# A fused cross-attention and mixture-of-experts block: the expert tail in another order, with GpSimd doing one expert's last step and the last two experts done by halves

## The chip, the cores and the metric

One core of a Trainium2 chip runs the whole kernel. Its engines work side by side and meet at semaphores: TensorE (matmuls and transposes, into PSUM), VectorE, ScalarE, GpSimd and SyncE, which here only issues transfers. The metric is the device time of the core in microseconds (us); less is better.

## The reference

Two layers with residuals, on 2 x 1024 tokens of width 256. The first is cross-attention to 77 context rows. The second is attention over the pair of tokens at the same position, a layer norm, a router that sends every token to one of 8 experts with room for 256 tokens each, and another layer norm:

```python
h = jnp.einsum('ecd,edf->ecf', disp, w1) + b1[:, None, :]
y = (jnp.einsum('ecf,efd->ecd', h, w2) + b2[:, None, :]).reshape(E * cap, D)
out = jnp.where(keep[:, None], gate_val[:, None] * y[jnp.minimum(slot, E * cap - 1)], 0.0)
...
y1 = _ln(x + _mha(x, ...), ln1_g, ln1_b)
y2 = _ln(y1 + _moe(y1, wg, w1, b1, w2, b2), ln2_g, ln2_b)
return y2
```

No nonlinearity stands between w1 and w2. The kernel therefore multiplies the two weights of an expert into one 256 x 256 matrix, and the two biases into one row.

## The kernel before

All semaphores, and the order of the instructions on each engine, are written out by hand.

**Main part (to about 170 us).** Eight tiles of 2 x 128 tokens go through attention, router and layer norm. TensorE fills its gaps with the weight products of the experts: `w12_units` (L895) does 16 units per expert, each a 128 x 128 by 128 x 256 product over one of 8 row blocks of the hidden width, and every unit shows as two matmul instructions. `UNITS` says how many units go into which gap; the last gap holds all 16 units of expert 7. `b12_sums(e)` (L906) sums b1 times w2 into PSUM for the bias of an expert, `b12_add(e)` (L650) on VectorE adds it to b2 in `b12p`. A token's row (its normalized value, the residual and two words) is scattered by GpSimd to its slot in `slot_rows` in HBM, by `scatter` (L300).

**The expert tail.** For each expert e from 0 to 7 these steps run, each on its own engine:

- SP loads its 256 rows (L230 to L240), in order of experts; for expert 0 in two transfers, the normalized values (L235, semaphore `s_xe[0]`) ahead of the rest (L236, `s_xe0`). Ahead of expert 3's load SP waits for the last bias sums (`s_bp`), behind it stands the last base store.
- TensorE transposes the rows, `slots_transposed(e)` (L1051 to L1060, 4 instructions), into one of three banks. It multiplies by the expert's matrix (L1069, 8 instructions, with the transposes of the next expert in between) on top of the bias product `bias(e)` (L975 to L988, 2 instructions), which is issued two experts ahead: experts 0 and 1 before the tail, then e + 2 behind product e. Five banks rotate, so from expert 5 on a bias product waits for `s_z`, the sums of the expert that used the bank.
- ScalarE copies the transposes to SBUF, `xeT_copy(e)` (L490, recorded on L383). It takes the square root of the variance, `z_deviation(e)` (L494), and normalizes, `z_norm(e)` (L444, two instructions on L448). Its loop does deviation e, copy e + 3, normalization e (L502 to L506).
- VectorE adds gate times result to the token, `expert_sum(e)` (L739, two instructions on L746), with `minus_mean_rstd(e - 1)` (L772) between the two; then statistics (L756), variance (L762), and for the expert before the layer norm's gain `gained` (L777) and the kept residual `expert_out` (L782), both over 512 columns. The reciprocal of the deviation (L767) opens the next turn. Only expert 7 has its gain and output in two halves, `last_out` (L784).
- GpSimd scatters an expert's rows to the output, two indirect transfers of 128 rows (L363 to L373), once the rows are ready (`s_zo`).

In the head of the tail, TensorE's order is: 16 units of expert 7, `slots_transposed(0)`, `b12_sums(7)`, product 0.

Of the kernel before, what the change touches and what calls it, by code (L numbers as in the profile page):

```python
# [29 lines left out]


UNITS = [(0, 0, 0), (4, 6, 2), (4, 6, 2), (4, 4, 4), (4, 6, 2), (4, 6, 2), (4, 6, 2), (4, 4, 4), (4, 8, 4), (8, 4, 16)]

def block_kernel(nc, x_tok, x_fm, wx, ctx_fm, ctx_nat, mask, win, wnat, wo, cols, rows_in, b1t, w12in, b2, cst_in, out, xdisp):
    with ExitStack() as ctx:
# [134 lines left out]
        def bc(t):  # L173
            return t.unsqueeze(1).broadcast_to([P, L, D])

        block = ctx.enter_context(nc.Block())

        @block.sync
        def _(sp):
            sp.dma_start(wx_sb[:, :, :], wx).then_inc(s_wx, 16)  # L180
            sp.dma_start(x_ft[:, 0], x_fm[:, 0]).then_inc(s_xf[0], 16)
            sp.dma_start(x_sb[:, 0], x_tok[:, 0]).then_inc(s_xt[0], 16)
            sp.wait_ge(s_xf[0], 16)
            sp.dma_start(wn_sb, wnat).then_inc(s_wn, 16)
            sp.dma_start(win_sb[:, :, 0:D], win[:, :, 0:D]).then_inc(s_win, 16)
            sp.dma_start(win_sb[:, :, W_V2:W_END], win[:, :, D:]).then_inc(s_win, 16)
            sp.dma_start(x_ft[:, 1], x_fm[:, 1]).then_inc(s_xf[1], 16)
            sp.dma_start(x_sb[:, 1], x_tok[:, 1]).then_inc(s_xt[1], 16)
            sp.dma_start(wo_sb[:, :, 0:D], wo).then_inc(s_wo, 16)
            sp.dma_start(rows[:, :, :].rearrange("p r d -> p (r d)"), rows_in.partition_broadcast(P)).then_inc(s_rows, 16)  # L190
            sp.dma_start(x_ft[:, 2:4], x_fm[:, 2:4]).then_inc(s_xf[2], 16)
            sp.dma_start(x_sb[:, 2:4], x_tok[:, 2:4]).then_inc(s_xt[2], 16)
            sp.wait_ge(s_win, 32)
            sp.dma_start(ring[:, 0].rearrange("p w t d -> p (w t d)"), w12in[0]).then_inc(s_w[0], 16)
            sp.dma_start(b1c[:, :, :].rearrange("p t e -> p (t e)"), b1t).then_inc(s_b1, 16)
            sp.wait_ge(s_zb, 1)
            sp.dma_start(b12p[0:32, :, :].rearrange("p e d -> p (e d)"), b2.partition_broadcast(32)).then_inc(s_b2, 16)
            sp.wait_ge(s_rows, 16)
            sp.dma_start(ring[:, 1].rearrange("p w t d -> p (w t d)"), w12in[1]).then_inc(s_w[1], 16)
            sp.wait_ge(s_w[0], 16)  # L200
            sp.dma_start(x_ft[:, 4:NJ], x_fm[:, 4:NJ]).then_inc(s_xf[3], 16)
            sp.dma_start(x_sb[:, 4:NJ], x_tok[:, 4:NJ]).then_inc(s_xt[3], 16)
            sp.wait_ge(s_zero, 1)
            sp.wait_ge(s_w[1], 16)
            for e in range(E):
                sp.dma_start(xdisp[e * CAP:(e + 1) * CAP].rearrange("(p r) d -> p (r d)", p=P), zero).then_inc(s_zd, 16)

            def load_w(e):
                sp.wait_ge(s_w12p, e - 1)
                sp.wait_ge(s_bp, e - 1)  # L210
                sp.dma_start(ring[:, e % 2].rearrange("p w t d -> p (w t d)"), w12in[e]).then_inc(s_w[e % 2], 16)

            def store_base(j):
                sp.wait_ge(s_based, j + 1)
                sp.dma_start(out_t[:, :, j], x_sb[:, j]).then_inc(s_bst, 16)

            load_w(2)
            load_w(3)
            store_base(0)
            store_base(1)  # L220
            load_w(4)
            store_base(2)
            load_w(5)
            store_base(3)
            store_base(4)
            load_w(6)
            store_base(5)
            load_w(7)
            store_base(6)
            sp.wait_ge(s_scat, 16 * T)  # L230
            for e in range(E):
                if e == 3:
                    sp.wait_ge(s_bp, E)
                if e == 0:
                    sp.dma_start(slots[:, e, :, 0:D], xe_rows[:, e, :, 0:D]).then_inc(s_xe[e], 16)  # L235
                    sp.dma_start(slots[:, e, :, D:DW], xe_rows[:, e, :, D:DW]).then_inc(s_xe0, 16)  # L236
                else:
                    sp.dma_start(slots[:, e], xe_rows[:, e]).then_inc(s_xe[e], 16)
                if e == 3:
                    store_base(7)  # L240
            sp.wait_ge(s_out, 16 * 2 * E)

        @block.gpsimd
        def _(pool):
# [75 lines left out]
            for k in range(NJ + 3):  # L320
# [38 lines left out]
                if 2 <= k < NJ + 2:  # L359
                    rstd("b", k - 2)  # L360
                    minus_mean(k - 2)

            for e in range(E):  # L363
                pool.wait_ge(s_zo, e + 1)
                if e == 0:
                    pool.wait_ge(s_bst, 16 * NJ)
                for s in range(2):
                    c = (e * 2 + s) * D
                    if e == E - 1 and s:
                        pool.wait_ge(s_zo, E + 1)  # L370
                    pool.indirect_dma_start(out=out_rows, out_offset=bass.IndirectOffsetOnAxis(ap=slots_i[:, e, s, TOK:TOK + 1], axis=0),  # L371
                                            in_=zo[:, c:c + D], in_offset=None,
                                            bounds_check=L * NJ * P - 1, oob_is_err=False).then_inc(s_out, 16)  # L373

        @block.scalar
        def _(act):
# [67 lines left out]
            def z_norm(e):  # L444
                act.wait_ge(s_nmr, e + 1)
                for s in range(2):
                    c = (e * 2 + s) * D
                    last = act.activation(zo[:, c:c + D], zt[:, c:c + D], ACT.Identity, scale=rsz[:, e, s:s + 1], bias=nmr[:, e, s:s + 1])  # L448
                    if e == E - 1 and s == 0:
                        last.then_inc(s_zh, 1)  # L450
                last.then_inc(s_zh, 1)

# [48 lines left out]
                    w12_copy(E - 1)  # L501
            for e in range(E):  # L502
                z_deviation(e)
                if e + 3 < E:
                    xeT_copy(e + 3)
                z_norm(e)  # L506

        @block.vector
        def _(dve):
# [224 lines left out]
                if k >= 2:  # L734
                    stats_b(k - 2)
            b12_add(E - 2)
            b12_add(E - 1)

            def expert_sum(e):  # L739
                dve.wait_ge(s_xe[e], 16)  # L740
# [33 lines left out]
            def gained(e):  # L774
                zs = zo[:, e * 2 * D:(e + 1) * 2 * D].rearrange("p (s d) -> p s d", s=2)
                dve.wait_ge(s_zh, e + 1)
                dve.tensor_tensor(zs, zs, bc(rows[:, R_G2, :]), ALU.mult).then_inc(s_zg, 1)  # L777

            def expert_out(e):
                zs = zo[:, e * 2 * D:(e + 1) * 2 * D].rearrange("p (s d) -> p s d", s=2)  # L780
                dve.wait_ge(s_zg, e + 1)
                dve.tensor_tensor(zs, zs, slots[:, e, :, D:2 * D], ALU.add).then_inc(s_zo, 1)  # L782

            def last_out(s):  # L784
                c = ((E - 1) * 2 + s) * D
                dve.wait_ge(s_zh, E + s)
                dve.tensor_tensor(zo[:, c:c + D], zo[:, c:c + D], rows[:, R_G2, :], ALU.mult).then_inc(s_zg, 1)
                dve.wait_ge(s_zg, E + s)
                dve.tensor_tensor(zo[:, c:c + D], zo[:, c:c + D], slots[:, E - 1, s, D:2 * D], ALU.add).then_inc(s_zo, 1)

            dve.wait_ge(s_based, NJ)
            dve.wait_ge(s_scat, 16 * T)
            for e in range(E):
                if e:
                    inverse_deviation(e - 1)
                expert_sum(e)
                sum_stats(e)
                if e:
                    gained(e - 1)
                sum_variance(e)  # L800
                if e:
                    expert_out(e - 1)
            inverse_deviation(E - 1)
            minus_mean_rstd(E - 1)
            for s in range(2):
                last_out(s)

        @block.tensor
        def _(pe):
# [182 lines left out]
            for k in range(NJ + 2):  # L992
# [47 lines left out]
                    bias_setup()  # L1040
                if 1 <= k <= NJ:
                    o_transposes(k - 1)
                gap(k, 2)
                if 1 <= k <= NJ:
                    if k >= 2:
                        pe.wait_ge(s_r, k - 1)
# [4 lines left out]
            def slots_transposed(e):  # L1051
                pe.wait_ge(s_xe[e], 16)
                if e >= 3:
                    pe.wait_ge(s_xeT, e - 2)
                if e == 2:
                    pe.wait_ge(s_w12, E)
                for c in range(2):
                    for s in range(2):
                        last = pe.transpose(xeT_banks[e % 3][:, (c * 2 + s) * P:(c * 2 + s + 1) * P], slots[:, e, s, c * P:(c + 1) * P], ident)
                last.then_inc(s_xeTp, 1)  # L1060

            slots_transposed(0)
            pe.wait_ge(s_pick, NJ)
            b12_sums(E - 1)
            for e in range(E):
                pe.wait_ge(s_xeT, e + 1)
                for s in range(2):
# [3 lines left out]
                    if s == (e == 0) and e + 1 < E:  # L1071
                        slots_transposed(e + 1)
                last.then_inc(s_yep, 1)
                if e + 2 < E:
                    if e + 2 >= 5:
                        pe.wait_ge(s_z, e - 2)
                    bias(e + 2)


# [59 lines left out]
```

## Time and profile before

| | before |
|---|---|
| median of 3 runs | 214.47 us (214.34 to 215.8) |
| the profiled execution | 215.61 us, its span 213.9 us |
| TensorE matmul busy | 192.0 us (90%) |
| VectorE busy | 153.8 us (72%) |
| GpSimd busy | 108.7 us (51%) |
| ScalarE busy | 67.9 us (32%) |
| mean granted TensorE clock | 0.964 |

Times in the profile count from the first instruction and belong to one execution. Matmuls are pipelined and their ends are modelled, so on TensorE the starts are to be read, and differences of starts. TensorE is busy to about 198 us and has nothing to do in the last 15.

### The profile page before, as it was taken

How to read it: one execution, taken by the hardware profiler on the slowest of the kernel's cores; microseconds unless marked ns; L12 is line 12 of the kernel's file. 1: busy time of each engine (PE TensorE's matmuls, PEld its weight loads, DVE VectorE, ACT ScalarE, POOL GpSimd, SP SyncE). 2: the span in 40 equal slices, each digit the busy share in tenths (PEclk: the TensorE clock that was granted, in tenths of full speed). 3: DMA queues.
4: the chain of work that ended last, by engine and by line, in shares of the span. 5: the costliest groups of instructions: out<-in, count | busy, mean ns of one | idle time of the engine just before them, and what ended most of it. 6: DMA issues, size and time to landing. Idle time of an engine off the chain costs nothing.

```text
span 213.9 us, 3279 instructions
## 1 busy us (share of the span) xinstructions
PE 192.0 (90%) x1022; PEld 146.1 (68%) x1022; DVE 153.8 (72%) x504; ACT 67.9 (32%) x179; POOL 108.7 (51%) x151
## 2 busy tenths in 40 slices
PE   7969999999999999999999999889999999999000
PEld 3748778777877867867786786676787777777000
DVE  0635656898798798899879879979748104699970
ACT  2121312332432351252243235133131172466430
POOL 2443324122657566478267557557462840076673
PEclk9996999999999999999999999999999999999855
DMA  6999999961802933002282185390384199712201
GB/s 178 281 409 442 251 404 411 397 229 31 349 18 102 311 132 147 3 0 98 49 333 110 52 267 192 108 368 28 122 272 176 61 293 307 276 51 74 93 22 51
DMA packets 12153, 40.10 MB, mean 187 GB/s; under 512 B 1901, under 2 KB 5249, under 8 KB 10824
## 3 DMA queue, kind: packets, MB, share of 16 engines
q1 hardware_dynamic: 9520, 34.41, 45.4%
q0 software_dynamic: 2096, 5.05, 6.6%
q10 hardware_dynamic: 520, 0.44, 0.7%
q8 instruction: 8, 0.13, 0.2%
q14 instruction: 9, 0.07, 0.1%
HBM read 28.62 MB, written 12.62 MB: 193 GB/s over the span
## 4 chain that ended last, share of the span: by engine, by line
PE 59%; DVE 24%; DMA 5%; issue 5%; ACT 3%; SPq 1%; POOL 1%; POOLq 1%; DVEq 0%
PE psW L902 21%; PE psP L879 7%; PE psTB L816 7%; PE psTA L841 4%; DMA x_sb<-in_x_tok 3%; PE psKV L872 3%; PE psQV L862 2%; PE psP L916 2%; DVE disp L777 2%; DVE stats_z L756 2%; DVE xres L546 2%; PE psQV L860 2%; DVE disp L612 2%; DVE rg L600 2%; DMA arena<-in_x_fm 2%
## 5 line engine op out<-in xcount | busy, mean ns | idle before, releaser
L902 PE MATMUL psW<-ring 128*128 128x256 f32 x256 | 60.0, 381 | 0.0
L902 PEld LDWEIGHTS psW<-ring 128*128 128x128 f32 x256 | 47.7, 190 | 6.8 <-issue 0.9
L371 POOL DMA_INDIRECT out_x<-disp,arena x16 | 16.6, 1038 | 19.3 <-DVE disp L782 12.5
L305 POOL DMA_INDIRECT slot_rows<-disp,slot x16 | 16.2, 1015 | 12.5 <-issue 5.1
L260 POOL TENSOR_TENSOR disp<-xres,rows 128x512 f32<-128x512 f32 x8 | 10.3, 1284 | 16.3 <-DVE o_sb L584 16.3
L816 PE MATMUL psTB<-arena,wc 128*128 128x256 f32 x64 | 16.3, 400 | 1.3 <-DVE xres L546 1.3
L879 PE MATMUL psP<-wo_sb,oT 128*128 128x264 f32 x64 | 15.9, 392 | 0.0
L872 PE MATMUL psKV<-win_sb,hd 128*128 128x512 f32 x32 | 15.1, 593 | 0.0
L816 PEld LDWEIGHTS psTB<-arena,wc 128*128 128x128 f32 x64 | 11.8, 194 | 3.1 <-issue 1.7
L879 PEld LDWEIGHTS psP<-wo_sb,oT 128*128 128x128 f32 x64 | 11.7, 190 | 3.1 <-issue 1.1
L391 ACT ACTIVATE x1T<-psTB 128x512 f32<-128x512 f32 x8 | 4.8, 597 | 27.7 <-PE psTB L816 27.7
L286 POOL TENSOR_TENSOR zw<-zn,rows 128x512 f32<-128x512 f32 x8 | 10.3, 1292 | 4.5 <-ACT zn L437 4.5
L591 DVE TENSOR_TENSOR r_sb<-psP,hb 128x528 f32<-128x528 f32 x8 | 5.7, 708 | 9.7 <-PE psP L879 9.7
L256 POOL TENSOR_TENSOR rstd_b<-mv_b,mhalf 128x2 f32<-128x2 f32 x8 | 5.7, 709 | 13.1 <-DVE mv_b L518 13.1
L862 PE MATMUL psQV<-win_sb,hT 128*128 128x396 f32 x32 | 12.0, 496 | 0.0
L256 POOL TENSOR_TENSOR rstd_x<-mv_x,mhalf 128x2 f32<-128x2 f32 x8 | 5.7, 717 | 12.2 <-DVE mv_x L518 12.2
L266 POOL TENSOR_TENSOR hb<-h_sb,bo 128x512 f32<-128x512 f32 x8 | 10.1, 1268 | 2.8 <-DVE bo L691 2.6
L383 ACT ACTIVATE hT<-psTA 128x512 f32<-128x512 f32 x8 | 4.8, 597 | 21.0 <-PE psTA L841 21.0
L383 ACT ACTIVATE oT<-psTA 128x512 f32<-128x512 f32 x8 | 4.8, 597 | 19.1 <-PE psTA L841 19.1
L437 ACT ACTIVATE zn<-disp,nmb,rstd_b 128x256 f32<-128x256 f32 x16 | 8.7, 590 | 6.5 <-POOL nmb L281 6.5
L256 POOL TENSOR_TENSOR rstd_h<-mv_h,mhalf 128x2 f32<-128x2 f32 x8 | 5.7, 712 | 9.0 <-DVE mv_h L518 9.0
L860 PE MATMUL psQV<-win_sb,hT 128*128 128x268 f32 x32 | 9.3, 414 | 0.7 <-ACT hT L383 0.7
(170 smaller groups left out, 412.9 us busy)
## 6 DMA issues: line engine op xcount, KB each, us to landing
ring<-in_w12in SPq DMA_DIRECT2D x8, 2048.0 KB, 8.7
slot_rows<-disp SPq DMA_DIRECT2D x8, 514.0 KB, 7.4
arena<-slot_rows SPq DMA_DIRECT2D x7, 514.0 KB, 6.2
out_x<-x_sb SPq DMA_DIRECT2D x8, 256.0 KB, 3.7
arena<-in_x_fm SPq DMA_DIRECT2D x1, 1024.0 KB, 8.5
x_sb<-in_x_tok SPq DMA_DIRECT2D x1, 1024.0 KB, 10.6
win_sb<-in_win SPq DMA_DIRECT2D x1, 640.0 KB, 7.0
rows<-in_rows SPq DMA_DIRECT2D x1, 640.0 KB, 8.0
```

The costliest lines, as they stand in the source:

```text
L256: pool.tensor_tensor(dst, var, mhalf[:, :], ALU.pow).then_inc(s_rs[n], 1)
L260: pool.tensor_tensor(disp_lj[:, :, j, D:2 * D], xres[:, j % 2], bc(rows[:, R_BE2, :]), ALU.add).then_inc(s_xb, 1)
L266: pool.tensor_tensor(hb[:, j % 2, :, 0:D], h_sb[:, j % 2], bc(bo2[:, 0:D]), ALU.add).then_inc(s_hb, 1)
L286: pool.tensor_tensor(zw[:, :, :], zn[:, :, :], bc(rows[:, R_G2, :]), ALU.mult).then_inc(s_zw, 1)
L305: pool.indirect_dma_start(out=xdisp, out_offset=bass.IndirectOffsetOnAxis(ap=slot[:, l, j:j + 1], axis=0), in_=disp[:, l * NJ + j, :], in_ ...
L371: pool.indirect_dma_start(out=out_rows, out_offset=bass.IndirectOffsetOnAxis(ap=slots_i[:, e, s, TOK:TOK + 1], axis=0), in_=zo[:, c:c + D] ...
L816: last = pe.matmul(TB[:, h * L * P:(h + 1) * L * P], wc[:, c, h * P:(h + 1) * P], x_ft[:, j, c, :], start=(c == 0), stop=(c == 1))
L860: pe.matmul(QV[:, 0, 0:W_V2], hT[:, c, 0:P], win_sb[:, c, 0:W_V2], start=(c == 0), stop=(c == 1))
L862: pe.matmul(QV[:, 1, 0:W_KV], hT[:, c, P:2 * P], win_sb[:, c, 0:W_KV], start=(c == 0), stop=(c == 1))
L872: last = pe.matmul(KV[:, :], hd[:, c, :], win_sb[:, c, W_KV:W_END], start=(c == 0), stop=(c == 1))
L879: last = pe.matmul(PP[:, l, 0:GC], oT[:, c, l * P:(l + 1) * P], wo_sb[:, c, :], start=(c == 0), stop=(c == 1))
L902: mm = pe.matmul(AC[:, c * D:(c + 1) * D], ring[:, e % 2, 0, t, c * P:(c + 1) * P], ring[:, e % 2, 1, t, :], start=(t == 0), stop=(t == 7))
```

## The change

- TensorE: the last gap's 16 units leave the main loop. It issues 12 of them, then `slots_transposed(0)`, then the last 4 (`LAST`). `b12_sums(7)` moves from ahead of product 0 to behind it. Each bias product from expert 2 on is issued directly ahead of its own product, one expert later than before.
- VectorE: the add of expert 7's bias sums moves behind expert 0's variance. Expert 0's gain and output add are left to GpSimd. Experts 6 and 7 both have gain and output add in halves of 256 columns; expert 6's four halves are placed between the steps of expert 7.
- GpSimd: gain and output add of expert 0, over 512 columns, ahead of its scatters; for experts 6 and 7 each scatter waits for its own half.
- ScalarE: normalization e now ahead of the copy of transposes e + 3.
- SP: the wait for the last bias sums ahead of expert 3's load is gone.

```diff
+LAST = 4
@@
+        def halves(e, s):
+            return E - 1 + 2 * (e - (E - 2)) + s
@@ sync
             for e in range(E):
-                if e == 3:
-                    sp.wait_ge(s_bp, E)
@@ gpsimd
+            zs = zo[:, 0:2 * D].rearrange("p (s d) -> p s d", s=2)
+            pool.wait_ge(s_zh, 1)
+            pool.tensor_tensor(zs, zs, bc(rows[:, R_G2, :]), ALU.mult).then_inc(s_zg, 1)
+            pool.wait_ge(s_zg, 1)
+            pool.wait_ge(s_xe0, 16)
+            pool.tensor_tensor(zs, zs, slots[:, 0, :, D:2 * D], ALU.add).then_inc(s_zo, 1)
             for e in range(E):
-                pool.wait_ge(s_zo, e + 1)
...
-                    if e == E - 1 and s:
-                        pool.wait_ge(s_zo, E + 1)
+                    pool.wait_ge(s_zo, halves(e, s) if e >= E - 2 else e + 1)
@@ scalar
-                    if e == E - 1 and s == 0:
+                    if e >= E - 2 and s == 0:
                         last.then_inc(s_zh, 1)
@@
                 z_deviation(e)
+                z_norm(e)
                 if e + 3 < E:
                     xeT_copy(e + 3)
-                z_norm(e)
@@ vector
             b12_add(E - 2)
-            b12_add(E - 1)
@@
             def gained(e):
...
+                dve.wait_ge(s_zg, e)
@@
             def expert_out(e):
...
+                dve.wait_ge(s_zo, e)
@@
-            for e in range(E):
+            for e in range(E - 1):
                 if e:
                     inverse_deviation(e - 1)
                 expert_sum(e)
                 sum_stats(e)
-                if e:
+                if e >= 2:
                     gained(e - 1)
                 sum_variance(e)
-                if e:
+                if e >= 2:
                     expert_out(e - 1)
+                if e == 0:
+                    b12_add(E - 1)
+            inverse_deviation(E - 2)
+            expert_sum(E - 1)
+            half_gained(E - 2, 0)
+            sum_stats(E - 1)
+            half_out(E - 2, 0)
+            sum_variance(E - 1)
+            half_gained(E - 2, 1)
             inverse_deviation(E - 1)
+            half_out(E - 2, 1)
             minus_mean_rstd(E - 1)
             for s in range(2):
-                last_out(s)
+                half_gained(E - 1, s)
+                half_out(E - 1, s)
@@ tensor
-                gap(k, 2)
+                if k <= NJ:
+                    gap(k, 2)
@@ slots_transposed
+                if e == 1:
+                    pe.wait_ge(s_b12, E - 1)
@@
+            w12_units(E * 16 - UNITS[NJ + 1][2], E * 16 - LAST)
             slots_transposed(0)
-            pe.wait_ge(s_pick, NJ)
-            b12_sums(E - 1)
+            w12_units(E * 16 - LAST, E * 16)
             for e in range(E):
...
                 last.then_inc(s_yep, 1)
-                if e + 2 < E:
-                    if e + 2 >= 5:
-                        pe.wait_ge(s_z, e - 2)
-                    bias(e + 2)
+                if e == 0:
+                    pe.wait_ge(s_pick, NJ)
+                    b12_sums(E - 1)
+                if 2 <= e + 1 < E:
+                    if e + 1 >= 5:
+                        pe.wait_ge(s_z, e - 3)
+                    bias(e + 1)
```

`half_gained(e, s)` and `half_out(e, s)` are the two instructions of the former `last_out` for half s of expert e, each waiting for its count `halves(e, s)`.

## Rows read from the trace of the kernel before

**Rows 1.** The chain that ended last, in order of time: start us, us, what.

```profile
167.27 7.11 PE psW L902 x32
...
185.09 0.69 DVE disp L777
...
209.82 0.97 POOL out_x L371
```

**Rows 2.** Timeline of TensorE in the tail: start, us, line, operation, out<-in, count.

```profile
174.21 0.60 PE L1059 MATMUL psTA<-cst,arena 128*128 128x128 f32 x4
174.74 1.07 PE L916 MATMUL psP<-ring,b1c 128*32 128x256 f32 x16
175.74 1.99 PE L1069 MATMUL psQV<-w,ring 128*128 128x256 f32 x8
...
181.99 1.03 PE L1069 MATMUL psQV<-w,ring 128*128 128x256 f32 x4
182.85 0.60 PE L1059 MATMUL psTA<-cst,arena 128*128 128x128 f32 x4
183.29 1.03 PE L1069 MATMUL psQV<-w,ring 128*128 128x256 f32 x4
...
196.25 1.98 PE L1069 MATMUL psQV<-w,ring 128*128 128x256 f32 x8
```

**Rows 3.** Timeline of ScalarE: copy of transposes 3, normalization 0.

```profile
183.49 0.60 ACT L383 ACTIVATE ring<-psTA 128x512 f32<-128x512 f32 x1 [2.25 <-PE psTA L1059]
183.98 1.08 ACT L448 ACTIVATE disp<-disp,nmr,rstd_z 128x256 f32<-128x256 f32 x2
```

**Rows 4.** Timeline of VectorE: sums of experts 2 and 7, output of expert 6.

```profile
186.51 0.46 DVE L746 SCALAR_TENSOR_TENSOR disp<-psQV,arena 128x256 f32<-128x256 f32 x1
...
202.04 0.46 DVE L746 SCALAR_TENSOR_TENSOR disp<-psQV,arena 128x256 f32<-128x256 f32 x1
...
204.50 0.66 DVE L782 TENSOR_TENSOR disp<-disp,arena 128x512 f32<-128x512 f32 x1
```

**Rows 5.** Timeline of GpSimd: its arithmetic, then scatters of experts 5 and 6.

```profile
172.44 1.27 POOL L286 TENSOR_TENSOR zw<-zn,rows 128x512 f32<-128x512 f32 x1 [1.21 <-ACT zn L437]
173.79 1.09 POOL L290 TENSOR_TENSOR x_sb<-zw,disp 128x512 f32<-128x512 f32 x1
187.35 1.06 POOL L371 DMA_INDIRECT out_x<-disp,arena  x1 [12.47 <-DVE disp L782]
...
204.12 1.15 POOL L371 DMA_INDIRECT out_x<-disp,arena  x1 [0.30 <-issue]
205.95 0.97 POOL L371 DMA_INDIRECT out_x<-disp,arena  x1 [0.68 <-issue]
```

**Rows 6.** Issue of expert 0's first load; its landing; landing of the seven others (L238).

```profile
170.41 0.47 SPq L235 DMA_DIRECT2D arena<-slot_rows  x1
...
DMA to landing us min/median/max: 3.3/3.3/3.3
...
DMA to landing us min/median/max: 5.1/6.2/8.4
```

**Rows 7.** Windows: stretch, us, busy PE, PEld, DVE, ACT, POOL, granted clock, DMA share, GB/s.

```profile
14.00:15.65 1.65, 0.05 (x1) 0.03 (x1) 1.32 (x9) 0.00 (x0) 0.26 (x1) 1.00 1.02 420
...
17.70:21.10 3.40, 3.40 (x11) 2.65 (x10) 1.68 (x2) 0.60 (x1) 1.89 (x2) 0.50 1.03 437
```

**Rows 8.** VectorE beside GpSimd, timelines of both; then all instructions of line L562.

```profile
143.50 1.26 POOL L266 TENSOR_TENSOR hb<-h_sb,bo 128x512 f32<-128x512 f32 x1
143.99 1.06 DVE L562 TENSOR_TENSOR hd<-hT 128x256 f32<-128x256 f32 x1 [0.36 <-ACT hT L383]
145.01 1.27 POOL L286 TENSOR_TENSOR zw<-zn,rows 128x512 f32<-128x512 f32 x1 [0.25 <-ACT zn L437]
146.04 0.92 DVE L600 SCALAR_TENSOR_TENSOR rg<-r_sb,mv_y,rows 128x256 f32<-128x256 f32 x2
...
L562 DVE TENSOR_TENSOR hd<-hT x8: 425/886/1458, 22.7 to 144.0; 128x256 f32<-128x256 f32 x8
```

More of the change, by code:

```diff
@@ L781, in expert_out, with half_gained, half_out @@
                 dve.wait_ge(s_zg, e + 1)
+                dve.wait_ge(s_zo, e)
                 dve.tensor_tensor(zs, zs, slots[:, e, :, D:2 * D], ALU.add).then_inc(s_zo, 1)
-            def last_out(s):
-                c = ((E - 1) * 2 + s) * D
-                dve.wait_ge(s_zh, E + s)
+            def half_gained(e, s):
+                c = (e * 2 + s) * D
+                dve.wait_ge(s_zh, halves(e, s))
                 dve.tensor_tensor(zo[:, c:c + D], zo[:, c:c + D], rows[:, R_G2, :], ALU.mult).then_inc(s_zg, 1)
-                dve.wait_ge(s_zg, E + s)
-                dve.tensor_tensor(zo[:, c:c + D], zo[:, c:c + D], slots[:, E - 1, s, D:2 * D], ALU.add).then_inc(s_zo, 1)
+            def half_out(e, s):
+                c = (e * 2 + s) * D
+                dve.wait_ge(s_zg, halves(e, s))
+                dve.tensor_tensor(zo[:, c:c + D], zo[:, c:c + D], slots[:, e, s, D:2 * D], ALU.add).then_inc(s_zo, 1)
             dve.wait_ge(s_based, NJ)
             dve.wait_ge(s_scat, 16 * T)
-            for e in range(E):
+            for e in range(E - 1):
                 if e:
```

## Prediction

> **What bounds the kernel now.** I read the chain of work that ended last first, in order of time. Its last part has three owners. Until 183.5 us it is TensorE: the 32 matmul instructions of the last expert's weight product take 7.11 us without a break. Then a copy and a normalization on ScalarE, and from 185.09 on VectorE, instruction after instruction, until the last scatter of GpSimd at 209.82 [rows 1]. So the end is set by when VectorE gets going and how long it needs per expert.
>
> VectorE's timeline gives the pace: the sum of expert 2 starts at 186.51 and that of expert 7 at 202.04, so 15.53 / 5 = 3.11 us per expert [rows 4]. TensorE's own pace is 3.03: four product instructions 0.86 (182.85 - 181.99), transposes 0.44 (183.29 - 182.85), four more 0.86, and a bias product 0.86: the 14.26 us from product 2 to product 7 hold five products of 1.73, five sets of transposes and four bias products, which leaves 3.4 for the four. It is done at 196.25 + 1.98 = 198.23, nearly 4 us before VectorE begins expert 7 [rows 2, 4]. TensorE is ahead, and VectorE started late: it waited idle for ScalarE's normalization of expert 0 (183.98, 1.08 long), which stood behind the copy of expert 3's transposes (183.49), which needed TensorE's transposes of 182.85 [rows 1, 2, 3].
>
> The very end belongs to GpSimd. After expert 6's rows are ready (204.50 + 0.66 = 205.16) its scatter starts at 205.95, and four of them follow each other 1.29 us apart to 209.82 [rows 1, 4, 5]. Counted from expert 7's sum (202.04) the last scatter starts 7.78 us later.
>
> **The head of the tail on TensorE.** Now the transposes of expert 0 start at 174.21, behind all of the weight product; the bias sums of expert 7 take 174.74 to 175.74; product 0 starts at 175.74 [rows 2]. After the change the transposes stand ahead of the last four units, that is 8 of the 32 instructions or 8 x 0.222 = 1.78 us. TensorE reaches them at 167.27 + 24 x 0.222 = 172.6. But expert 0's rows are not there: their load is issued at 170.41 and lands 3.3 us later, at 173.7 [rows 1, 6]. Nothing ahead of it moves, so TensorE stalls for 1.1 us, where the cover was the rest of the weight product. Queued behind the waiting transposes are the last four units and product 0. Then: weights and first transpose at 173.9, 0.53 for the four, the units 1.78, product 0 at 176.2 instead of 175.74, done at 177.95 (8 x 0.22). Expert 0's copy on ScalarE lies under the four units, which is what the bias sums did before.
>
> Next on TensorE: transposes 1 (0.5), bias sums of expert 7 (1.0), product 1 with transposes 2 (1.75 + 0.45), bias 2 (0.86), so product 2 starts at about 182.5; it was 181.99 [rows 2]. TensorE is half a microsecond later, although the bias product of a later expert now lies behind it. Before product 7 all bias products are made up, and it ends near 198.2 + 0.5 + 0.86 = 199.6. That is the bias product's move costed, 0.86 at the end of TensorE, hidden as long as VectorE is slower.
>
> **VectorE's start.** Expert 0's gain and residual (1.3 us for two instructions of 0.69 and 0.66) go to GpSimd, so VectorE skips them and the wait for expert 0's normalization. It runs the sums and statistics of expert 1, and needs for expert 2 the end of product 2 and the deviation of expert 1. Product 2's last four start at 182.5 + 0.86 + 0.44 = 183.8 and take 1.03, with 0.1 for the semaphore: 184.95 [rows 2]. The deviation comes behind the copy of transposes 3: that copy moves from 183.49 to 184.0, the next instruction starts 0.49 behind it [rows 3], and I allow 0.3 for the square root itself: 184.8. So expert 2's sum starts at 184.95 instead of 186.51: **1.55 us gained**. From there on the pace of 3.11 is VectorE's own. The normalization ahead of the copy on ScalarE costs TensorE nothing: a copy of transposes is used two products later. What is late there is the deviation, now behind copy 4: transposes 4 at about 186.4, copy 187.0, deviation at 187.5; VectorE has the variance of expert 2 ready at about 184.95 + 2.5 (it ends just after the output add begins, 204.50 - 202.04 = 2.46 behind the sum [rows 4]). A tie, after which TensorE pulls ahead by 0.08 per expert.
>
> The add of expert 7's bias sums moves from ahead of expert 0 to behind its variance, where VectorE waits anyway: nothing. The waits for expert 0 on the output semaphores go to zero too: GpSimd works from about 183.7 to 186.1 (1.27 + 1.09 [rows 5]), the output add for expert 1 on VectorE comes at about 187.4, and GpSimd's first scatter then stands in an otherwise idle stretch (in the trace it idles 12.47 us until 187.35 [rows 5]).
>
> **SP's queue.** The wait ahead of load 3 falls, so loads 3 to 7 and the last base store are issued earlier; an issue takes 0.5, so load 3 follows those of 0 (two), 1 and 2 at about 172.4. No load was last in any wait, so I take 0; were load 0 as slow as the slowest of the seven others (8.4 us, median 6.2) the tail would wait, but before and after alike [rows 6].
>
> **The last two experts by halves.** Reference point: expert 7's sum. Expert 6's first half is normalized 1.2 us after it (scaled mean about 0.5 behind the sum's start, half of a normalization 0.6), where the two sums take 0.95: VectorE waits 0.25, then gain 0.42, statistics, output half at 2.7, second half at 3.7 (both halves were ready at 205.16 - 202.04 = 3.12). Four half instructions, some 0.38 apart by my estimate from half of 0.69 and 0.66 and a fixed part, cost about 0.2 more than the two, plus the 0.25 of waiting; expert 7's rows are some 0.3 later. GpSimd hides that: the scatter of expert 5 runs until 204.12 + 1.15, 3.23 after the reference [rows 5]. With 0.3 between instructions the first scatter of expert 6 can start at 3.53 instead of 3.91, then 1.29 each, the last at 7.40 instead of 7.78: **0.38 gained**. Bounds: 0 if the half comes late, 0.8 if GpSimd had nothing in front.
>
> **The sum.** 1.55 + 0.38 = 1.93 us. The profiled span of 213.9 becomes 211.97. Its execution took 215.61, so 1.7 lies around the span, and it is 1.14 above the median of 214.47; I carry the difference over: 214.47 - 1.93 = **212.5 us**.
>
> **Rival 1, no stall at the transposes** (the rows are seen sooner, or the stall is made up elsewhere): TensorE 1.1 us earlier everywhere, gain 3.0, 211.4. Against it: the issue time and the landing are in the trace, and the load is already first in line.
>
> **Rival 2, GpSimd's arithmetic blocks VectorE.** VectorE's subtraction with both inputs in SBUF took 1.06 at 143.99, behind a GpSimd addition that began at 143.50 and ended at 144.76; the shortest of its kind is 0.425 [rows 8]. GpSimd's addition for expert 0 runs about 185.0 to 186.1, and VectorE's tiny scaled mean of expert 1, with two SBUF inputs, falls due at 185.35. Blocked, it would be 0.75 late, and with it normalization 1 and all that follows: 214.47 - 1.93 + 0.75 = 213.3. Against it: the two scalar-tensor-tensor instructions at 146.04, with GpSimd's multiplication of 145.01 to 146.28 still running, ended together at 146.96; had the first waited for 146.28, two of 0.46 would have ended at 147.2 [rows 8]. The Trainium skill, page "SBUF — State Buffer", section "Who interferes with whom", says that a VectorE instruction with two SBUF inputs contends with a GpSimd one that reads SBUF and that the second to issue fully blocks. By that rule the result is rival 2's; the trace agrees with it for the subtraction and not for the pair at 146.04.
>
> **Rival 3, the stall costs clock.** Between 17.7 and 21.1 the granted clock was half, after a stretch of 14.00 to 15.65 in which TensorE was busy 0.05 us [rows 7]. A stall of 1.1 us is shorter, and full work surrounds it. If it still brings one such stretch of 3.4 us at 1.2 GHz, TensorE loses 1.7, expert 2 starts when it did, and only the end's 0.38 less a little is left: 214.2.
>
> **Rival 4, slower.** The same, but the clock stays low for two such stretches: TensorE loses 3.4, and the result is 214.47 - 1.93 + 3.4 = 215.9. It decides from 3.9 us at half clock on (1.93 lost). Against it: the stretch at the start ended by itself although TensorE's work then was thinner.
>
> **How the numbers follow.** Chances: my forecast 0.62 (its own range 211.9 to 213.0, from the 0 and 0.8 of the end and 0.3 us of landing time), rival 1 0.12, rival 2 0.13, rival 3 0.08, rival 4 0.05. The range from 211.2 to 214.0 takes in rivals 1 and 2 and leaves out 3 and 4 and a little on the fast side. One per cent, what a measurement of this kernel can tell from no change, is 2.14 us, a limit of 212.33. Faster by more: rival 1 and 0.26 of my forecast's 0.62, so 0.38. Slower by more needs 216.6, of rival 4 and of what I have not thought of: 0.05. The rest, 0.57, is within 1%.
>
> **What would show it.** After: a gap in TensorE's weight loads of about 1.1 us at 172.6 to 173.7, ahead of expert 0's transposes; product 2 at 182.5; expert 2's sum at about 185.0, steps of 3.11; expert 7's at 200.5; the last scatter 7.4 us behind it; TensorE done by 199.6. Rival 1 shows no gap; rival 2 a nmr instruction near 0.8 long beside GpSimd's addition; rivals 3 and 4 a granted clock of 0.5 after 173. I am wrong if expert 2's sum starts anywhere but 184.7 to 185.3, or if VectorE's steps are no longer 3.11.

## The result, and the profile after

The changed kernel takes 213.75 us (median of 12 runs, 212.67 to 216.72), the one before 215.2 in the 12 runs beside them. The ratio is 0.993, with a 95% interval of 0.9903 to 0.9957: about 1.5 us faster, between 0.9 and 2.1. Runs more than 1.5% above the fastest of their kernel are in the medians but not in the ratios, here and in the table below. Its profiled span is 212.1 us (213.9 before).

An execution scatters by more than the change is worth, and the traces show where: the tail begins at anything from 165.6 to 169.4 us in the executions shown below. In the two that began it last, e4's and e10's, the mean granted TensorE clock up to that point was 0.97, in the earliest, e5's, 1.00; from there to 200 us it was 1.00 in all three. So I compare **the tail**, from the first matmul of expert 7's weight product to the start of the last scatter. Before, by its timeline:

```profile
167.20 7.17 PE L902 MATMUL psW<-ring 128*128 128x256 f32 x32
```

and 209.82 at the other end [rows 1]: 42.62 us. After the change, first SP's timeline, then TensorE's:

```profile
169.41 0.37 SPq L220 DMA_DIRECT2D out_x<-x_sb  x1
169.82 0.47 SPq L238 DMA_DIRECT2D arena<-slot_rows  x1
```

```profile
166.59 5.45 PE L924 MATMUL psW<-ring 128*128 128x256 f32 x24
173.37 0.66 PE L1084 MATMUL psTA<-cst,arena 128*128 128x128 f32 x4 [1.34 <-DMA arena<-slot_rows]
173.86 1.89 PE L924 MATMUL psW<-ring 128*128 128x256 f32 x8
175.59 1.89 PE L1094 MATMUL psQV<-w,ring 128*128 128x256 f32 x8
...
181.97 1.03 PE L1094 MATMUL psQV<-w,ring 128*128 128x256 f32 x4
...
197.10 1.89 PE L1094 MATMUL psQV<-w,ring 128*128 128x256 f32 x8
```

These answer to [rows 2]. TensorE now stands still for 1.34 us at expert 0's transposes, released by the load. VectorE's timeline around expert 2's sum, and expert 7's sum, beside [rows 4]:

```profile
184.29 0.17 DVE L773 RECIPROCAL rstd_z<-dev_z 128x2 f32<-128x2 f32 x1 [0.88 <-ACT dev_z L503]
184.41 0.48 DVE L752 SCALAR_TENSOR_TENSOR disp<-psQV,arena 128x256 f32<-128x256 f32 x1
184.81 0.87 DVE L778 SCALAR_TENSOR_TENSOR nmr<-mv_z,rstd_z 128x2 f32<-128x2 f32 x1
185.61 0.47 DVE L752 SCALAR_TENSOR_TENSOR disp<-psQV,arena 128x256 f32<-128x256 f32 x1
...
188.65 0.15 DVE L778 SCALAR_TENSOR_TENSOR nmr<-mv_z,rstd_z 128x2 f32<-128x2 f32 x1
...
200.73 0.46 DVE L752 SCALAR_TENSOR_TENSOR disp<-psQV,arena 128x256 f32<-128x256 f32 x1
```

GpSimd's timeline, beside [rows 5]:

```profile
183.15 1.27 POOL L368 TENSOR_TENSOR disp<-disp,rows 128x512 f32<-128x512 f32 x1 [8.86 <-ACT disp L455]
184.49 1.18 POOL L371 TENSOR_TENSOR disp<-disp,arena 128x512 f32<-128x512 f32 x1
...
204.14 1.06 POOL L378 DMA_INDIRECT out_x<-disp,arena  x1 [0.35 <-issue]
205.50 0.97 POOL L378 DMA_INDIRECT out_x<-disp,arena  x1 [0.30 <-issue]
206.78 0.97 POOL L378 DMA_INDIRECT out_x<-disp,arena  x1 [0.31 <-DVE disp L800]
208.06 0.97 POOL L378 DMA_INDIRECT out_x<-disp,arena  x1 [0.30 <-issue]
```

The tail is 208.06 - 166.59 = 41.47 us, 1.15 shorter. The row to look at is 184.81: expert 1's scaled mean (`minus_mean_rstd(1)`, L778), two numbers per partition, takes 0.87 us, where its twin for expert 2 takes 0.15. It ends at 185.68; GpSimd's addition ends at 185.67.

### The profile page after: what moved, and what is told of

It is laid out like the page before. It is cut to its first block, busy times and chain, and to the rows that moved or that the text cites. A ratio compares the mean times of both kernels' runs of the same rounds, so it can differ in the third digit from the quotient of the medians.

```text
span 212.1 us, 3292 instructions
## 1 busy us (share of the span) xinstructions
PE 191.9 (90%) x1021; PEld 146.4 (69%) x1022; DVE 153.0 (72%) x504; ACT 67.6 (32%) x179; POOL 111.0 (52%) x153
## 4 chain that ended last, share of the span: by engine, by line
issue 28%; POOL 25%; PE 18%; DVE 12%; DMA 11%; ACT 2%; SPq 1%; POOLq 1%; DVEq 0%
DMA slot_rows<-disp,slot 4%; PE psW L924 4%; POOL zw L289 4%; POOL hb L269 3%; POOL x_sb L293 3%; DMA x_sb<-in_x_tok 3%; POOL slot_rows L308 3%; POOL disp L263 3%; POOL rstd_b L259 2%; POOL rstd_y L259 2%; DMA arena<-in_x_fm 2%; PE psTB L838 2%; DMA arena<-slot_rows 2%; PE psKV L894 2%; POOL nmb L284 1%
## 5 line engine op out<-in xcount | busy, mean ns | idle before, releaser
L838 PE MATMUL psTB<-arena,wc 128*128 128x256 f32 x64 | 15.6, 387 | 1.6 <-DVE xres L553 1.6
L752 DVE SCALAR_TENSOR_TENSOR disp<-psQV,arena 128x256 f32<-128x256 f32 x8 | 3.7, 475 | 10.5 <-PE psQV L1094 10.5
L455 ACT ACTIVATE disp<-disp,nmr,rstd_z 128x256 f32<-128x256 f32 x16 | 8.7, 593 | 6.9 <-DVE nmr L778 6.9
```

Source lines behind the costliest of these rows:

```text
L838: last = pe.matmul(TB[:, h * L * P:(h + 1) * L * P], wc[:, c, h * P:(h + 1) * P], x_ft[:, j, c, :], start=(c == 0), stop=(c == 1))
```

## The experiments

All are the changed kernel with one edit (or the sum of edits where said). The columns count from the start of the weight product; "stall" is TensorE's wait at expert 0's transposes; the last column is the time's ratio to the kernel before, with its interval. Each ratio is to runs of the kernel before made beside that kernel, whose medians were 215.05 to 215.65 us; compare ratios, not the times of two rows.

| kernel | stall | sum of expert 2 | sum of expert 7 | tail | time, us | ratio |
|---|---|---|---|---|---|---|
| before | 0 | 19.31 | 34.84 | 42.62 | 215.2 | 1 |
| after | 1.34 | 17.82 | 34.14 | 41.47 | 213.75 | 0.993 (0.990 to 0.996) |
| e1 VectorE does expert 0 | 1.21 | 17.86 | 33.40 | 40.74 | 213.54 | 0.992 (0.987 to 0.996) |
| e2 addition later | 1.19 | 17.67 | 33.38 | 41.04 | 213.27 | 0.993 (0.988 to 0.997) |
| e3 2 units behind | 0.65 | 17.22 | 33.56 | 40.88 | 213.73 | 0.991 (0.987 to 0.996) |
| e4 expert 6 whole | 1.16 | 17.65 | 33.98 | 41.76 | 213.87 | 0.995 (0.992 to 0.999) |
| e5 e1 and e3 | 0.73 | 17.42 | 32.96 | 40.28 | 213.7 | 0.988 (0.981 to 0.994) |
| e6 old head | 0 | 17.22 | 33.55 | 40.87 | 213.18 | 0.988 (0.981 to 0.994) |
| e7 load wait back | 1.34 | 18.29 | 34.17 | 41.50 | 214.59 | 0.994 (0.990 to 0.998) |
| e8 copy first | 1.53 | 18.96 | 35.63 | 42.96 | 215.47 | 1.001 (0.998 to 1.005) |
| e9 e5 and load first | 0 | 16.88 | 32.43 | 39.75 | 212.57 | 0.988 (0.983 to 0.993) |
| e10 e1 and e6 | 0 | 17.33 | 32.88 | 40.20 | 213.02 | 0.991 (0.988 to 0.994) |
| e11 load first | 0.1 | 16.63 | 32.96 | 40.29 | 212.87 | 0.989 (0.985 to 0.994) |

The intervals of the ratios are 0.5 to 1.3 points wide. By time alone most variants are not told apart from each other: e8 is from most of them, but not from e4, e7 or the kernel before. Each tail comes from one execution. The effect of an edit is read from the tail and its rows.

### e1: VectorE does expert 0's last step

```diff
-            pool.tensor_tensor(zs, zs, bc(rows[:, R_G2, :]), ALU.mult).then_inc(s_zg, 1)
...
-            pool.tensor_tensor(zs, zs, slots[:, 0, :, D:2 * D], ALU.add).then_inc(s_zo, 1)
@@ vector, for gained and expert_out
-                if e >= 2:
+                if e:
```

> The changed kernel, but expert 0's gain and output add are VectorE's again; nothing is left out. I measure each kernel's tail from the start of expert 7's weight product on TensorE to the start of the last scatter: 42.6 us before, 41.5 after the change. Theory A (GpSimd's addition of 1.18 us holds VectorE's scaled mean of expert 1, 0.87 long instead of 0.15, and everything behind it is 0.72 late): no scaled mean is longer than 0.2; the two instructions of 0.69 and 0.66 go into an idle stretch of 0.88 in expert 1's turn and cost about 0.2 to 0.3; tail 41.0, time 0.5 us below the changed kernel. Rival B (the long scaled mean is only a record of a wait for the reciprocal, or GpSimd's share really relieves VectorE): tail 42.0 or more, slower than the changed kernel by 0.5 or more.

The tail fell by 0.73 to 40.74. VectorE's timeline:

```profile
184.10 0.69 DVE L778 TENSOR_TENSOR disp<-disp,rows 128x512 f32<-128x512 f32 x1
...
184.87 0.66 DVE L784 TENSOR_TENSOR disp<-disp,arena 128x512 f32<-128x512 f32 x1
...
185.90 0.15 DVE L772 SCALAR_TENSOR_TENSOR nmr<-mv_z,rstd_z 128x2 f32<-128x2 f32 x1
```

The two instructions that the change took off VectorE fit into time in which it waited for expert 1's deviation anyway: expert 2's sum comes at 17.86 instead of 17.82. As the load landed 0.12 earlier in this execution (transposes at 6.66, not 6.78), the two cost some 0.16 of start; e10 against e6, neither of which has a stall, gives 0.11 (17.33 and 17.22). The scaled mean takes 0.15, and from expert 2's sum to expert 7's it is 15.54 instead of 16.32. So the GpSimd part of the change relieved VectorE of 0.1 to 0.2 us and cost it 0.78.

### e2: only the addition is put off

```diff
             pool.wait_ge(s_xe0, 16)
+            pool.wait_ge(s_nmr, 2)
             pool.tensor_tensor(zs, zs, slots[:, 0, :, D:2 * D], ALU.add).then_inc(s_zo, 1)
```

> The changed kernel, but GpSimd waits for the scaled mean of expert 1 before it adds for expert 0; nothing is left out. Theory A: the scaled mean takes 0.15; expert 7's sum comes 0.7 earlier relative to expert 2's (5 x 3.11 = 15.6 instead of 16.3); the addition now ends about when expert 1's gain on VectorE falls due, so up to 0.2 may come back there; tail 40.8 to 41.0 instead of 41.5. Rival B (it is not the addition that holds it): the scaled mean stays at 0.87 and the tail at 41.5.

VectorE's, then GpSimd's timeline:

```profile
184.00 0.15 DVE L779 SCALAR_TENSOR_TENSOR nmr<-mv_z,rstd_z 128x2 f32<-128x2 f32 x1
...
184.58 0.75 DVE L763 BATCH_NORM_STATS2 stats_z<-disp 128x6 f32<-128x256 f32 x2
185.31 0.74 DVE L785 TENSOR_TENSOR disp<-disp,rows 128x512 f32<-128x512 f32 x1
```

```profile
184.32 1.18 POOL L372 TENSOR_TENSOR disp<-disp,arena 128x512 f32<-128x512 f32 x1 [0.72 <-DVE nmr L779]
186.40 1.33 POOL L379 DMA_INDIRECT out_x<-disp,arena  x1 [0.89 <-POOL disp L372]
...
206.97 0.97 POOL L379 DMA_INDIRECT out_x<-disp,arena  x1 [0.30 <-issue]
```

The same addition in the same place, only after the scaled mean, and the 0.72 us are gone: from expert 2's sum to expert 7's it is 15.71 instead of 16.32. That settles the cause. The statistics at 184.58, with one input in SBUF, ran beside the addition and kept their 0.75. The tail fell by only 0.43. From 186.40 to 206.97 GpSimd's 16 scatters follow one another with about 0.3 us between them, (206.97 - 186.40) / 15 = 1.37 each. Having spent its time on arithmetic first, GpSimd's queue has become the bound (its first scatter starts at 20.47, e1's at 18.75), and the last scatter starts 7.66 behind expert 7's sum instead of 7.33.

### e3: two units behind the transposes

```diff
-LAST = 4
+LAST = 2
```

> The changed kernel with 2 units instead of 4 behind expert 0's transposes; nothing is left out. If the stall of TensorE at the transposes (1.34 us, for the load of expert 0's rows) is lost time, then moving 0.88 us of units ahead of it saves 0.8 to 0.9: product 0 starts 1.35 us behind the transposes instead of 2.2, expert 2's sum and all behind it are 0.85 earlier, tail 40.6, stall 0.5. If other work hides the stall, as ScalarE's copy of the transposes being the real limit of product 0, product 0 starts later than 1.8 behind the transposes and the tail stays above 41.2.

TensorE's timeline:

```profile
174.77 0.66 PE L1084 MATMUL psTA<-cst,arena 128*128 128x128 f32 x4 [0.65 <-DMA arena<-slot_rows]
...
176.12 1.98 PE L1094 MATMUL psQV<-w,ring 128*128 128x256 f32 x8
```

Product 0 starts 1.35 behind the transposes, as expected, and not 2.22. The gain is 0.6 rather than 0.85; 0.18 of the difference is the load, since in this execution the transposes came 6.96 us behind the start of the weight product instead of 6.78. The other 0.09 is lost between product 0 and expert 2's sum.

### e4: expert 6 whole

```diff
...
-            half_gained(E - 2, 0)
             sum_stats(E - 1)
-            half_out(E - 2, 0)
+            gained(E - 2)
             sum_variance(E - 1)
-            half_gained(E - 2, 1)
+            expert_out(E - 2)
             inverse_deviation(E - 1)
-            half_out(E - 2, 1)
```

> The changed kernel with expert 6's gain and output add whole again, as before the change, expert 7's in halves; nothing is left out. By my prediction the halves are worth 0.38 us on GpSimd: the last scatter starts 7.8 us behind expert 7's sum instead of 7.33, tail 41.9. If the halves are worth nothing because VectorE pays for them, it stays at 41.5.

From expert 7's sum to the last scatter it is 7.78 again, as before the change; the halves are worth 7.78 - 7.33 = 0.45. The trace is of e4's longest run (216.98 us), but in the tail it keeps the pace of the changed kernel: 16.33 us from expert 2's sum to expert 7's, there 16.32.

### e5: both mends

> The changed kernel with both mends together: VectorE does expert 0's gain and output add, and 2 units instead of 4 stand behind expert 0's transposes; nothing is left out. Tail, from the start of expert 7's weight product to the last scatter's start: 42.6 before, 41.5 after, 40.7 with the first mend alone, 40.9 with the second alone. If the two causes are independent (a blocked scaled mean on VectorE, a stall of TensorE ahead of product 0), their gains of 0.7 and 0.6 add: tail 40.1 to 40.2, time below both kernels, ratio to before near 0.988. If they share one cause the tail stays at 40.6 or more.

40.28, 1.19 below the changed kernel, where 0.73 and 0.59 add to 1.32. The gains add up but for 0.13, and the load was 0.26 later than in the changed kernel's trace, so nothing here speaks against two separate causes.

### e6: the old head

```diff
-            w12_units(E * 16 - UNITS[NJ + 1][2], E * 16 - LAST)
+            w12_units(E * 16 - UNITS[NJ + 1][2], E * 16)
             slots_transposed(0)
-            w12_units(E * 16 - LAST, E * 16)
+            pe.wait_ge(s_pick, NJ)
+            b12_sums(E - 1)
@@ behind product 0
-                if e == 0:
-                    pe.wait_ge(s_pick, NJ)
-                    b12_sums(E - 1)
```

> The changed kernel with the head of the tail as before: all 16 units, expert 0's transposes, the bias sums of expert 7, then product 0, and no bias sums behind product 0; nothing is left out. My theory says that the new head only trades the hidden copy for a stall of 1.3 us: without it there is no gap at the transposes, product 0 starts 8.5 us behind the start of the weight product instead of 9.0, and product 1 waits up to 0.8 for ScalarE's copy instead of doing the bias sums; expert 2's sum 0.4 to 0.7 earlier (17.1 to 17.4 instead of 17.8), tail 40.8 to 41.1. If the new head is worth what it costs, the tail is 41.5 or more.

40.87. Product 1 waits for the copy, but for less than the bias sums would have taken:

```profile
177.82 1.13 PE L1095 MATMUL psKV<-w,ring 128*128 128x256 f32 x4 [0.69 <-ACT ring L390]
```

The new head costs 0.6 us against the old one. It gave the load 1.8 us less time and then did a piece of work between transposes and product that is longer than the copy needs.

### e7: SP's wait put back

```diff
             for e in range(E):
+                if e == 3:
+                    sp.wait_ge(s_bp, E)
```

> The changed kernel with SP's wait for the bias sums of expert 7 ahead of expert 3's load put back; nothing is left out. I costed the wait's removal at 0. But the bias sums now end about 178.9, so load 3 is issued 6 us later than in the changed kernel and lands about 184, where TensorE wants to transpose expert 3 at 182.8. If that is so, removing the wait is a needed part of the change: TensorE stalls 1.0 to 1.5 us there, expert 3's sum comes 0.2 to 0.6 later, tail 41.7 to 42.1. If the loads have more slack than that: no stall, tail 41.5.

A miss. Load 3 was held up, but the profile shows TensorE waiting only 0.24 for it (the transposes of expert 3 start 0.41 later), and the tail is 41.50. Expert 2's sum is 0.47 later, yet nothing behind it is. VectorE's and GpSimd's timelines show why:

```profile
184.98 0.42 DVE L780 SCALAR_TENSOR_TENSOR nmr<-mv_z,rstd_z 128x2 f32<-128x2 f32 x1
```

```profile
184.21 1.18 POOL L373 TENSOR_TENSOR disp<-disp,arena 128x512 f32<-128x512 f32 x1
```

The scaled mean still ends with the addition (185.40 and 185.39); arriving later it only waits less. So this run says nothing of what the wait would cost in a kernel without the block.

### e8: the copy ahead of the normalization

```diff
                 z_deviation(e)
-                z_norm(e)
                 if e + 3 < E:
                     xeT_copy(e + 3)
+                z_norm(e)
```

> The changed kernel with ScalarE's old order, the copy of transposes e + 3 ahead of normalization e; nothing is left out. Normalization 0 then waits for the copy of transposes 3, deviation 1 stands behind it and expert 2's sum comes about 1.1 later (18.9 instead of 17.8 behind the start of the weight product); GpSimd's two instructions start 2 us later and may block VectorE's gain of expert 1. Tail 42.3 or more, so that this one line is worth 0.8 or more. If the order on ScalarE does not matter, the tail stays at 41.5.

42.96, longer than before the change. Expert 1's deviation is late (the reciprocal waits 1.86), then the scaled mean is held by GpSimd's multiplication, then expert 1's gain waits for its normalization. VectorE's, then GpSimd's timeline:

```profile
185.37 0.17 DVE L773 RECIPROCAL rstd_z<-dev_z 128x2 f32<-128x2 f32 x1 [1.86 <-ACT dev_z L503]
...
185.85 0.66 DVE L778 SCALAR_TENSOR_TENSOR nmr<-mv_z,rstd_z 128x2 f32<-128x2 f32 x1
...
188.21 0.69 DVE L784 TENSOR_TENSOR disp<-disp,rows 128x512 f32<-128x512 f32 x1 [0.51 <-ACT disp L455]
```

```profile
185.23 1.27 POOL L368 TENSOR_TENSOR disp<-disp,rows 128x512 f32<-128x512 f32 x1 [10.90 <-ACT disp L455]
```

In the presence of the rest this one line is worth about 1.3 us (42.96 - 41.47 = 1.49, of which 0.20 is a later load: transposes at 6.98, not 6.78), more than the whole change gained in the tail.

### e9, e10, e11: the load first

```diff
-            store_base(6)
             sp.wait_ge(s_scat, 16 * T)
@@ behind expert 3's load
+                    store_base(6)
                     store_base(7)
```

e11 is the changed kernel with this alone, e9 has it on top of e5, e10 is e1 and e6 together.

> The changed kernel with only the store of tile 6's base rows moved behind expert 3's load; nothing is left out. Stall at the transposes 0.4 to 0.9 instead of 1.34, product 0 earlier by as much, tail 40.6 to 41.0 instead of 41.5; the scaled mean of expert 1 stays at 0.87, since GpSimd moves along with the rest.

> The kernel with both mends (VectorE does expert 0's last step, 2 units behind the transposes) and a third: SP stores tile 6's base rows behind expert 3's load instead of ahead of expert 0's; nothing is left out. If TensorE's stall at the transposes of expert 0 comes from that load alone, the load is issued 0.4 us earlier, has no 256 KB store ahead of it and lands 0.5 to 1.0 earlier; the stall of 0.7 shrinks to 0.2 or less and the tail to 39.6 to 39.9 (40.3 with the two mends). If the scatters of tile 7 landing are the limit, the issue moves by less than 0.2 and the tail stays at 40.1 or more.

> The changed kernel with the old head of the tail and with VectorE doing expert 0's last step; nothing is left out. The old head alone gave a tail of 40.9, VectorE's alone 40.7, from 41.5. The scaled mean of expert 1 is 0.15 again, so 0.7 comes off: 40.1 to 40.2, the same as with 2 units behind the transposes (40.3). It would show that the new head gains nothing over the old one in any form tried. If it stays at 40.6 or more, the new head is what lets VectorE's form work.

TensorE's timeline of e11, then of e9; then from SP's timeline of e11 the issue of the load, and its landing:

```profile
172.16 0.66 PE L1084 MATMUL psTA<-cst,arena 128*128 128x128 f32 x4
```

```profile
172.63 0.60 PE L1078 MATMUL psTA<-cst,arena 128*128 128x128 f32 x4
...
176.11 0.66 PE L1078 MATMUL psTB<-cst,arena 128*128 128x128 f32 x4 [0.20 <-DMA arena<-slot_rows]
```

```profile
169.49 0.37 SPq L237 DMA_DIRECT2D arena<-slot_rows  x1
...
DMA to landing us min/median/max: 2.6/2.6/2.6
```

In e11 the stall is gone but for about 0.1, more than I expected: transposes 5.58 behind the start of the weight product instead of 6.78. The 256 KB store that SP issued ahead of the load (169.41 in the changed kernel) had held it up for 1.2 us: counted from the start of the weight product the load is issued at 2.91 instead of 3.23, and it lands 2.6 us after its issue instead of 3.5. The tail falls by 1.18. e9 has the shortest tail of all, 39.75, within what I expected, and a median of 212.57; now expert 1's load is what TensorE waits for, 0.20. It beats both kernels in the tail by 2.9 and 1.7 us; by time it beats the kernel before, and its interval still overlaps that of the changed one. e10 came out at 40.20 as expected: with 0.08 less than e5, the old head is as good as the new one with two units.

## Why the prediction was right or wrong

I forecast 212.5 us and a tail 1.93 shorter; it is 213.75, inside my range, and the tail is 1.15 shorter. What I gave as likeliest did not happen; rival 2 did, to which I gave 0.13 and a time of 213.3. That the time lies inside the range shows little: the range took in rival 2 from the start, and the kernel before measured 215.2 beside it, 0.73 above the 214.47 that I subtracted from. The time itself can't choose between my 1.93 and rival 2's 1.18, as its interval of 0.9 to 2.1 us holds both; the rows do.

**The head of the tail: right.** From the start of the weight product I had the transposes at 6.7, product 0 at 9.0, product 2 at 15.3; measured 6.78, 9.00, 15.38. The stall came (I said 1.1; it is 1.34). TensorE's last product starts at 197.10 and ends near 199, without slowing VectorE. e3, e6 and e11 confirm that the stall is lost time and that the load makes it. I took the load's place in the queue as given, and against rival 1 wrote that it "is already first in line", which it was not: SP issues a base store just ahead of it. e11 shows that this store was the cause of 1.2 us.

**VectorE's start: right.** Expert 2's sum at 17.82, I had 17.75. But "VectorE skips them" had little part in it: e1 has nearly the same start with the two instructions back.

**The pace: wrong, and this is the step that failed.** I wrote "From there on the pace of 3.11 is VectorE's own", and named steps other than 3.11 as a sign of being wrong. The first step was 3.85 (17.82 to 21.67), the later ones were 3.10 to 3.15: 15.53 us became 16.32 from expert 2's sum to expert 7's, and 0.72 of the 0.79 is the scaled mean that waits for GpSimd's addition. I had the mechanism, the place (185.35 forecast, against an addition from 185.0 to 186.1) and the price (0.75), and dismissed it on one row, the pair at 146.04 beside a GpSimd instruction that ends at 146.28 [rows 8]. The evidence was too thin, for it rested on 0.24 us of overlap. If a blocked instruction's own length is taken off its end, it really began 0.14 before GpSimd's recorded end: 185.68 - 0.15 = 185.53 in the changed kernel, where that end is 185.67; 145.05 - 0.425 = 144.62 in the row of before, against 144.76 [rows 8]; and in e2 the gain instruction, due at 185.31, is 0.05 longer than its usual 0.69, so it began at 185.36, against 185.50. Either GpSimd's recorded ends are 0.14 late, or the first 0.14 of a VectorE instruction needs nothing that GpSimd holds; the traces don't tell which. Both ways the pair at 146.04 could have lost 0.1 us at most, so it could not show a block of any size. (It took 0.92, the seven other pairs of L600 took 0.91; where the rest of that 0.1 went is open.)

What did speak was in the trace too. Seven of the eight subtractions of L562 fell due while GpSimd worked on L266, and every one was held until 0.14 before GpSimd's recorded end; the eighth, at 39.01 and with no arithmetic of GpSimd beside it, took 0.42. The longest, from the timelines of VectorE and GpSimd before:

```profile
91.22 1.46 DVE L562 TENSOR_TENSOR hd<-hT 128x256 f32<-128x256 f32 x1 [0.36 <-ACT hT L383]
91.13 1.27 POOL L266 TENSOR_TENSOR hb<-h_sb,bo 128x512 f32<-128x512 f32 x1
```

Seven rows for the block against one that could hardly show it: 0.13 was too low a chance. The Trainium skill, page "SBUF — State Buffer", section "Who interferes with whom", has the second to issue fully blocked when VectorE has two SBUF inputs and GpSimd reads SBUF; the runs agree for the scaled mean (0.87, 0.66 and 0.42 instead of 0.15 in three kernels), a scalar-tensor-tensor of two columns, as for the subtraction in [rows 8].

**The halves: right.** 0.38 forecast; 7.33 instead of 7.78, and e4 gives 0.45. The first scatter of expert 6 starts 3.41 behind expert 7's sum where I had 3.53.

**ScalarE's order: the direction right, the size not given.** I said that putting the normalization first costs nothing and let it stand inside the 1.55. e8 shows that without it all of the gain is gone (tail 42.96, ratio 1.001).

**SP's wait: 0 forecast, 0.03 measured,** but e7 can't tell whether that holds without the block.

**Rivals 1, 3 and 4** did not occur. The stall is there. The granted clock was full from the stall to the end of TensorE's work, in this row of the windows view (stretch, us, busy of PE, PEld, DVE, ACT, POOL, clock, DMA share, GB/s):

```profile
173.37:198.99 25.62, 25.62 (x132) 19.45 (x132) 18.79 (x61) 12.72 (x28) 12.36 (x12) 1.00 0.52 188
```

So the gain of 1.15 in the tail is made of a start 1.49 earlier (19.31 to 17.82), 0.79 given back in the first turn, and 0.45 at the end.

What made the start earlier is only partly taken apart. e10 has the old head and gives GpSimd no arithmetic in the tail, and its expert 2's sum still comes 1.98 ahead of before (17.33 against 19.31). So that gain comes from what is left: ScalarE's order, the moves of the bias products and of the add of expert 7's bias sums, and SP's wait. e8 puts about 0.9 of it on ScalarE's order (18.96 - 17.82, less 0.20 for its later load). None of these moves was put into the kernel before by itself.

## What to carry to other kernels

Work moved to GpSimd is not free where VectorE has an instruction with two SBUF inputs due meanwhile: the shortest instruction on the critical chain then waits for the longest one beside it, so check what VectorE issues in that stretch, and whether it had idle time for the work anyway. When a load is what a reordered step will wait for, look at what stands ahead of it in its queue before filling the wait with other work. And a row that is to refute a block must overlap the other engine's instruction by clearly more than the 0.14 us that recorded times left open here.

## What the runs showed that I had not expected

A blocked instruction's end is pinned to the blocker's: scaled means due at 184.81, 184.98 and 185.85 in three kernels ended within 0.01 us of GpSimd's recorded end (in e3, e4, e6 and e11, with 0.87 or 0.88, within 0.02), so an added delay of 0.47 ahead of one (e7) cost nothing. Taking off its own length, every blocked instruction began 0.13 to 0.15 before that recorded end. And one 256 KB store issued 0.41 us ahead of a load on the same queue delayed what waited for the load by 1.2 us.
